# Checks of the softmax sums split by halves, and the flag of the fallback pass computed ahead of the gates

**Trace summary.** One profiled execution on the slowest core, in us unless ns is written; L12 is line 12 of the kernel. 1 busy time (PEld: TensorE's weight loads), 2 busy tenths in 40 slices (PEclk: granted clock), 3 DMA queues, 4 the chain that ended last, 5 costly groups with the idle time before them and its releaser, 6 DMA issues.

```text
span 122.0 us, 3634 instructions; the slowest of 8 cores (118.9 to 122.0 us)
## 1 busy us (share of the span) xinstructions
PE 104.9 (86%) x1506; PEld 56.1 (46%) x1508; DVE 69.8 (57%) x290; ACT 75.0 (62%) x94; POOL 21.6 (18%) x22
## 2 busy tenths in 40 slices
PE   5789949999699999989999989999999996867920
PEld 1144615744355456455456455456454552413720
DVE  6467678688556786337786333382830208777710
ACT  4011642630898977898977898978899997001300
POOL 8940380003505001500002500000000000031000
PEclk9999998699999999999999999999999999999995
DMA  2458600123457014300012400015200000000010
GB/s 67 64 109 244 234 0 0 32 51 81 94 137 162 5 26 90 70 0 8 0 27 62 88 5 0 5 23 110 45 0 5 0 5 0 5 0 0 3 48 3
DMA packets 7142, 5.82 MB, mean 48 GB/s; under 512 B 1092, under 2 KB 6484, under 8 KB 7124
## 3 DMA queue, kind: packets, MB, share of 16 engines
q1 hardware_dynamic: 6836, 5.43, 18.9%
q10 hardware_dynamic: 288, 0.14, 0.5%
HBM read 2.73 MB, written 0.13 MB: 23 GB/s over the span
## 4 chain that ended last, share of the span: by engine, by line
PE 59%; ACT 18%; DVE 9%; POOL 3%; DMA 3%; issue 3%; DVEq 0%; ACTq 0%
PE ps L524 18%; PE ps L540 16%; ACT probs L402 16%; PE ps L421 7%; PE ps L462 5%; DMA cols<-columns_dram 3%; PE ps L557 3%; PE ps L456 2%; POOL pair_root L321 1%; POOL tail_small L341 1%; PE ps L627 1%; PE ps L473 1%; DVE gl L985 1%; PE ps L429 1%; POOL small L321 1%
## 5 line engine op out<-in xcount | busy, mean ns | idle before, releaser
L402 ACT ACTIVATE probs<-ps 128x1024 f32<-128x1024 f32 x64 | 62.2, 1021 | 13.2 <-PE ps L524 12.2
L540 PE MATMUL ps<-probs,V_op 128*32 128x256 f32 x512 | 34.3, 385 | 0.6 <-ACT probs L402 0.5
L524 PE MATMUL ps<-Q_op,K_op 32*128 32x256 bf16 x768 | 26.7, 269 | 3.1 <-ACT probs L402 2.9
L524 PEld LDWEIGHTS ps<-Q_op,K_op 32*128 32x128 bf16 x768 | 17.6, 92 | 17.3 <-issue 13.4
L421 PE MATMUL ps<-ones_bf 128*128 128x512 bf16 x72 | 20.5, 431 | 3.1 <-DVE ones_bf L662 1.5
L540 PEld LDWEIGHTS ps<-probs,V_op 128*32 128x32 f32 x512 | 13.4, 109 | 13.4 <-issue 3.6
L421 PEld LDWEIGHTS ps<-ones_bf 128*128 128x128 bf16 x74 | 7.6, 108 | 13.2 <-issue 4.0
L321 POOL TENSOR_TENSOR small<-small,half 128x4 f32<-128x4 f32 x4 | 4.0, 1009 | 39.8 <-DVE small L709 39.8
L321 POOL TENSOR_TENSOR pair_root<-pair_in,half 128x8 f32<-128x8 f32 x4 | 6.5, 1637 | 4.7 <-DVE pair_in L724 4.7
L341 POOL TENSOR_TENSOR tail_small<-tail_small,half 128x2 f32<-128x2 f32 x1 | 0.8, 802 | 37.0 <-DVE tail_small L948 37.0
L462 PE MATMUL ps<-w_att_sb,vT 128*128 128x128 f32 x32 | 6.2, 331 | 0.0
(11 more groups left out here) (147 smaller groups left out, 109.5 us busy)
## 6 DMA issues: line engine op xcount, KB each, us to landing
K_op<-k_parts SPq DMA_DIRECT2D x24, 64.0 KB, 2.2
x_tm<-x_dram SPq DMA_DIRECT2D x4, 256.0 KB, 5.2
Q_op<-q_parts SPq DMA_DIRECT2D x12, 48.0 KB, 2.0
K_op<-k_parts SPq DMA_DIRECT2D x3, 128.0 KB, 2.7
wmod_sb<-wmod_dram SPq DMA_DIRECT2D x1, 256.0 KB, 5.9
w_att_sb<-w_att_dram SPq DMA_DIRECT2D x1, 192.0 KB, 4.7
wg_f<-wgt_dram SPq DMA_DIRECT2D x1, 192.0 KB, 2.7
wu_f<-wut_dram SPq DMA_DIRECT2D x1, 192.0 KB, 3.6
```

Source lines behind the costliest of these rows:

```text
L402: act.activation(probs[:, j % PROBS, :], score_slot(j), ACT.Exp).then_inc(S["exped"], 1)
L524: ins = pe.matmul(score_slot(2 * pair + i // 2)[:, i % 2, QT * k:QT * (k + 1)], K_op[rows, b, g, P * (t + k):P * (t + k + 1)], Q_op[rows, ...
L540: ins = pe.matmul(sums(g)[32 * i:32 * (i + 1), :], V_op[:, kt, VW * h:VW * h + 32], probs[:, (2 * pair + i // 2) % PROBS, at:at + QT], sta ...
```

**Old kernel.**

| | before |
|---|---|
| time, median of 3 | 123.49 us (123.47 to 123.7) |
| the profiled execution's own time | 123.74 us |
| its span on the slowest core (core 4) | 122.0 us |
| spans of the 8 cores | 118.9 to 122.0 us |
| busy on core 4: PE, ACT, DVE, POOL | 104.9, 75.0, 69.8, 21.6 us |
| chain that ended last, by engine | PE 59%, ACT 18%, DVE 9%, POOL 3%, DMA 3%, issue 3% |
| last exponential (L402) ends | 101.5 us |
| last instruction counted as busy (L999) starts | 116.82 us |

**Computes.**

```python
mod = (_silu(L0_c) @ L0_wmod).reshape(...)            # sa, ca, ga, sb, cb, gb
ga = (2 * (ga >= 0) - 1) * jnp.maximum(jnp.abs(ga), 0.25)
gb = (2 * (gb >= 0) - 1) * jnp.maximum(jnp.abs(gb), 0.25)
h = _layernorm(x, axis=-1) * (1 + ca) + sa
x = x + ga * _L0_attn_ref(h, W1, b1, W2, b2, Wq, Wk, Wv, Wo)
h = _layernorm(x, axis=-1) * (1 + cb) + sb
x = x + gb * _L0_ffn_ref(h, w_gate, w_up, w_down)

# in _L0_attn_ref
v = _log_map_approx(mu, x)
q, k, vv = (v @ Wq.T), (v @ Wk.T), (v @ Wv.T)          # 16 heads
sc = jnp.einsum('bhqd,bhkd->bhqk', q * gh, k) / jnp.sqrt(dh)
at = jax.nn.softmax(sc, axis=-1)
out = jnp.einsum('bhqk,bhkd->bhqd', at, vv) ... @ Wo.T
return _project_static(_project_static(mu) + out * 0.1)

# in _L0_ffn_ref
h = jax.nn.silu(gate) * up
return jnp.einsum('bsh,dh->bsd', h, wd)
```

**Change tried.** The four checks run twice on 128 columns instead of once on 256, with eight result columns in `ok`. Those of half 0 stand right after the copies of half 0's sums, ahead of the evacuation of half 1; those of half 1 stand where all the checks stood. The one-column matmul of the flag moves on TensorE from behind the down projection to ahead of the gates, and into bank 7; the comparison moves on VectorE from behind `attend(0)` to ahead of the first product with the gates. Ahead of the down projection TensorE waits for the flag, which has its place before that in every case.

```diff
--- before.py
+++ after.py
@@ -169,7 +169,7 @@
         pair_in, pair_root = (sb(n, [P, NB, 2, TPB]) for n in ("pair_in", "pair_root"))
         tail_small = sb("tail_small", [P, 4, NQ])
         spare_col = sb("spare_col", [P, 2])
-        ok = sb("ok", [P, 4])
+        ok = sb("ok", [P, 8])
         flag_f = sb("flag_f", [P, 4])
         one_c = flag_f[:, 3:4]
         flag_i = sb("flag_i", [P, 2], I32)
@@ -616,11 +616,16 @@
                     ins = pe.transpose(M_bank[:, P * t:P * (t + 1)], h2[:, t, :], ident_sb)
                 ins.then_inc(S["h2T_ps"], 1)
                 keep_warm(2, bank(7))
+                if p == 0:
+                    pe.wait_ge(S["flag_in"], 1)
+                    pe.matmul(bank(7)[0:1, 0:1], flag_f[:, 0:1], flag_f[:, 1:2], start=True, stop=True)\
+                        .then_inc(S["flag_ps"], 1)
                 pe.wait_ge(S["h2T_done"], p + 1)
                 for w, first, done in ((wg_f, 0, "gate_ps"), (wu_f, NM, "up_ps")):
                     for m in range(NM):
                         pe.matmul(bank(first + m)[:, 0:QT], w[:, P * m:P * (m + 1)], h2_T[:, :], start=True, stop=True)\
                             .then_inc(S[done], 1)
+                pe.wait_ge(S["flag_ready"], 1)
                 for m in range(NM):
                     pe.wait_ge(S["glu_done"], NM * p + m + 1)
                     for t in range(NQ):
@@ -628,10 +633,6 @@
                                         start=m == 0, stop=m == NM - 1)
                         if m == NM - 1:
                             ins.then_inc(S["down_ps"], 1)
-                if p == 0:
-                    pe.wait_ge(S["flag_in"], 1)
-                    pe.matmul(bank(2)[0:1, 0:1], flag_f[:, 0:1], flag_f[:, 1:2], start=True, stop=True)\
-                        .then_inc(S["flag_ps"], 1)
 
             attend(0)
             pe.wait_ge(S["flag_ready"], 1)
@@ -921,6 +922,15 @@
 
             tail = Chain(dve, S["tail"])
 
+            def check_sums(half):
+                tail.after()
+                for i, (of, at_, how) in enumerate(((den_T, 10.0 * SUM_FLOOR, ALU.is_gt), (num_T, BIG, ALU.is_le),
+                                                    (num_T, -BIG, ALU.is_ge), (den_T, BIG, ALU.is_le))):
+                    n = 4 * half + i
+                    tail.did(dve.tensor_scalar(junk[:, 0:P], of[:, half, :], at_, None, how, ALU.min,
+                                               accum_out=ok[:, n:n + 1]))
+                    tail.after()
+
             def attend(p):
                 for half in range(2):
                     placed_den, placed_num = bank(DEN_BANK[half])[:, 0:P], bank(NUM_BANK[half])[:, 0:P]
@@ -936,6 +946,8 @@
                     dve.tensor_tensor(att_T[:, half, :], placed_num, rec_T[:, half, :], ALU.mult).then_inc(S["norm"], 1)
                     tail.did(dve.tensor_copy(den_T[:, half, :], placed_den))
                     tail.did(dve.tensor_copy(num_T[:, half, :], placed_num))
+                    if p == 0 and half == 0:
+                        check_sums(0)
 
                 arg, x0, var, rs = (tail_small[:, i, :] for i in range(4))
                 dve.wait_ge(S["wo_ps"], p + 1)
@@ -970,14 +982,11 @@
                         tail.did(ins)
                 ins.then_inc(S["h2_done"], 1)
                 if p == 0:
-
-                    tail.after()
-                    for i, (of, at_, how) in enumerate(((den_T, 10.0 * SUM_FLOOR, ALU.is_gt), (num_T, BIG, ALU.is_le),
-                                                        (num_T, -BIG, ALU.is_ge), (den_T, BIG, ALU.is_le))):
-                        tail.did(dve.tensor_scalar(junk[:, :], flat(of[:, :, :]), at_, None, how, ALU.min,
-                                                   accum_out=ok[:, i:i + 1]))
-                        tail.after()
-                    dve.tensor_reduce(flag_f[:, 0:1], ok[:, 0:4], AX.X, ALU.min).then_inc(S["flag_in"], 1)
+                    check_sums(1)
+                    dve.tensor_reduce(flag_f[:, 0:1], ok[:, 0:8], AX.X, ALU.min).then_inc(S["flag_in"], 1)
+                    dve.wait_ge(S["flag_ps"], 1)
+                    dve.tensor_scalar(flag_i[0:1, 0:1], bank(7)[0:1, 0:1], P - 0.5, None, ALU.is_lt)\
+                        .then_inc(S["flag_ready"], 1)
 
                 for m in range(NM):
                     n = NM * p + m
@@ -995,9 +1004,6 @@
                     dve.tensor_tensor(y[:, t, :], bank(6 + t)[:, 0:D], x1[:, t, :], ALU.add).then_inc(S["y_ready"], 1)
 
             attend(0)
-            dve.wait_ge(S["flag_ps"], 1)
-            dve.tensor_scalar(flag_i[0:1, 0:1], bank(2)[0:1, 0:1], P - 0.5, None, ALU.is_lt)\
-                .then_inc(S["flag_ready"], 1)
             dve.wait_ge(S["flag_ready"], 1)
             with dve.If(dve.value_load(flag_i[0:1, 0:1], min_val=0, max_val=1)):
                 for h in range(H):
```

**Predicted.** The prediction took the chain through the half-1 evacuation, ending in TensorE's branch over the second pass, as the bound. It summed +1.2 (half-0 checks) + 0.4 (gates) - 0.6 (earlier flag load) = +1.0 us to 124.5 us, range 123.9 to 125.2.

**Outcome.** Run time went up by 1.2%.

| | before | changed |
|---|---|---|
| time, median | 123.48 us (123.19 to 123.7, 4 runs) | 125.05 us (124.43 to 125.46, 4 runs) |
| ratio to before, 95% interval | | 1.0117 (1.008 to 1.0154) |
| profiled execution's own time | 123.74 us | 125.46 us |
| its span on the slowest core | 122.0 us (core 4) | 123.6 us (core 0) |
| spans of the 8 cores | 118.9 to 122.0 us | 119.3 to 123.6 us |

The changed kernel is slower by 1.57 us. From here on, medians and mean spans leave out, as the ratios do, the executions in which the cores of a die ran longer at a lower granted clock than the others. A mean span is that of all eight cores over the executions kept.

What follows compares the result with a forecast made beforehand.

Steps and rivals of the forecast that it cites:

- the earlier flag load: End of TensorE: the load needs only the last down matmul, so it comes 0.6 us earlier.
- the granted clock: TensorE's longer hole before the half-1 placement: a fall of its clock would push the time up; no size given.
- The half-0 checks: VectorE ahead of the half-1 evacuation: four checks, 0.32 to 0.33 us apart, 1.3 us in all, delay it by 1.2 us.
- The flag ahead of the gates: TensorE ahead of the gates: the flag's small matmul takes 0.19 us and the gates come 0.4 us later.
- the jump sets the end: TensorE's branch over the second pass ends last: 3.74 us, up to 121.6 of the span's 122.0 us.
- the way to "not slower": TensorE's 3.74 us branch gets shorter by 1 us or more, giving 123.5 us; same 0.05, faster 0.04.
- The store's end lies well before the jump's: End of the kernel: VectorE's and the store's ends lie well before the end of TensorE's branch; no size given.

**Why the prediction was right, and where its steps missed.**

The prediction gave 124.5 us with a range of 123.9 to 125.2, against 123.49 us before; 125.05 us was measured, slower by 1.57 us, ratio 1.0117 (1.008 to 1.0154). Direction and range held. That the number came so close is in part luck: the earlier flag load gave back 1.2 us and not 0.6, and the granted clock, at nothing in the sum, took more than that difference away again. With filler matmuls in both of the holes that the change opens on TensorE the time was 123.74 us, outside the range that was forecast and not clear of no change.

**The main cause of the slowdown is that the four checks of half 0 stand ahead of the evacuation of half 1, on the chain that sets the end.** They delay it by 1.2 us (it started 0.15 us behind the copy before, 1.36 us behind it after), and TensorE's hole ahead of it grows from 0.60 to 1.80 us, behind which its granted clock fell on five of eight cores. With the checks by halves alone, and the flag left where it was, the kernel took 125.44 us, ratio 1.0145, and the mean span of the cores rose by 1.63 us; with the flag's move alone the ratio was 1.0016 (0.9976 to 1.0055) and the mean span fell by 0.29 us.

In the mean of the eight cores of the profiled executions, the stretch from the last exponential to the end grew by 0.94 us, from 20.30 to 21.24. Its parts are 1.20 of checks, 0.35 of gates held for the flag, 1.24 back at the end and 0.04 back between gates and y, 0.27 in all; and 0.69 of the clock, 0.34 of it behind the first hole and 0.35 in the gates. So the checks alone outweigh the whole slowdown, the earlier flag load pays most of them back, and what is left to see is for the larger part the clock.

Point by point:

1. *The half-0 checks cost 1.2 us (right).* The prediction took 0.32 to 0.33 us for each check of 128 columns, from 0.46 us for one of 256, and found a hole of only 0.15 us in front of the evacuation. Measured: 0.33 us apart, and 1.36 us in place of 0.15 between the copy of half 0's numerators and the evacuation, so 1.2 us.

2. *The flag ahead of the gates costs 0.4 us (right).* TensorE, in order, held the gates until the flag's column was reduced and multiplied. From the transposes of h2 to the gates it was 1.16 us before and 1.50 to 1.51 us after on every core: 0.35 us.

3. *The earlier flag load saves 0.6 us (mis-sized, it was 1.1 to 1.5 us).* The prediction let the load wait for the end of the last down matmul; its own two times for that, 117.0 and 116.51 us, are 0.5 us apart, a slip of 0.1. It does not wait: with the flag ready early, TensorE's sequencer loads it while the down projection is still under way, 0.51 to 0.85 us ahead of the first y addition, where it was 0.57 to 0.64 us behind it. From the first y addition to the end that took the mean of the cores from 5.41 to 4.17 us. That the jump sets the end was right. Made to load the flag after the y additions again, the changed kernel took 5.32 us there, and its mean span rose from 121.51 to 122.62 us. The branch itself took 3.3 to 3.9 us before and after, so the way to "not slower" that the prediction named, a jump shorter by 1 us, did not come.

4. *TensorE's granted clock left out of the sum (the step that failed).* The prediction named a fall of the clock in the longer hole only as something that could push the time up. In the profiled execution it happened in the tail of seven of eight cores, and of none before. Where VectorE checked half 0, TensorE stood idle for 1.80 us instead of 0.60 and then ran at a granted clock of down to 0.51 in the mean of the 4 us from 104 to 108, which cost 0.24 to 0.90 us on five cores. Core 2 lost the most. These are its lines (start us, duration us), and below them those of core 0, whose clock held here:

```profile
104.82 1.08 PE L571 MATMUL ps<-O_sb,fixed_sb 128*32 128x128 f32 x16 [1.80 <-DVE O_sb L940]
...
106.23 1.06 PE L421 MATMUL ps<-ones_bf 128*128 128x512 bf16 x2 [0.33 <-issue]
...
106.52 0.29 DVE L946 TENSOR_TENSOR att_T<-ps,rec_T 128x128 f32<-128x128 f32 x1
...
107.22 0.80 PE L578 MATMUL ps<-w_att_sb,att_T 64*128 64x128 f32 x4
```

```profile
106.04 0.29 DVE L946 TENSOR_TENSOR att_T<-ps,rec_T 128x128 f32<-128x128 f32 x1
...
106.39 0.49 PE L578 MATMUL ps<-w_att_sb,att_T 64*128 64x128 f32 x4 [0.42 <-DVE att_T L946]
```

   The placement took 1.08 us in place of 0.65, and the reciprocal behind it started 0.23 us later against it. The output projection of half 1 started 0.41 us behind the normalised values in place of 0.06, since filler matmuls (L421) at the low clock still ran in front of it. The projection itself took 0.80 us in place of 0.49, and VectorE went on 0.31 us later against its start. These three make up the 0.90 us: from there to the transposes of h2 both cores took 4.9 us, so the fillers further on cost nothing. On the other four cores the placement took 0.64 to 0.98 us, and the loss lies at one or more of the same three places.

   On two more cores, the slowest among them, the gates ran at the low clock after the wait for the flag, 5.69 and 5.70 us to the y additions in place of 4.35: 1.34 us. With six filler matmuls in the first hole, all eight cores needed 8.1 us from the evacuation to the transposes, and the ratio fell to 1.0054 (1.001 to 1.0098). With two more in the wait for the flag, no core lost clock in the tail and it was 1.0029 (0.9997 to 1.006), 123.74 us: about what the change costs without what the clock did. The Trainium skill, page "TensorE: Matmul & The Clock Gate", section "Part 1: The HAM clock gate (the "warmup" mystery)", has the clock at 1.2 or 2.4 GHz depending on how busy the engine has been. The trace agrees: the granted clock is 1.00 ahead of the hole, and where it falls behind it the stretch's mean comes down to 0.51.

5. *The store's end lies well before the jump's (wrong, without effect on the sum).* Before, the store of y was issued at 116.7 and 117.1 us, ahead of the branch at 117.9, and landed in 1.6 us. Changed, on the slowest core, the branch begins at 119.3 while the stores are issued at 119.3 and 119.7; the second landed only after 3.4 us, at 123.1, beside the end of the jump at 123.3. With TensorE's flag load held back until after the y additions it was 1.6 us again.

From the slowest core before (core 4) to the slowest one changed (core 0) the pieces add up: evacuation 0.91 us later (1.20 of checks, less 0.29 because the last exponential ended that much earlier on this core), gates 0.35 later, 1.34 of low clock in them, 1.20 back by the earlier load against y, 0.2 for a longer branch: 0.91 + 0.35 + 1.34 - 1.20 + 0.2 = 1.6 us, from 122.0 to 123.6.

What stays open: which core loses its clock in the gates, and whether the wait for the flag is the cause. It was on 2 of 8 cores of the changed kernel's profiled execution, on 1 of 8 each in three others with a wait for the flag there, and on none of the 16 cores with that wait filled, so the count speaks for the wait as the cause and is too small to prove it.

**What to carry to other kernels.**

Work on an engine that waits soon after is free only if it fits in the hole in front of the next instruction on the chain: 1.3 us of checks in a hole of 0.15 us cost 1.2 us. Where such work opens a hole on TensorE, count the clock too, and fill the hole with matmuls before judging the rest: here filling two holes of 1.80 and 0.52 us took the ratio from 1.0117 to 1.0029. At the end of a program look at the sequencers, not only at busy time: loading a flag early on the engine with the longest jump was worth 1.1 us of mean span, and 1.2 us from the first y addition to the end.

**What the runs showed of the hardware.**

- The compare-and-branch that jumps over the second pass took 3.3 to 3.9 us on TensorE, before and changed, but 45 ns on ScalarE and GpSimd and 76 ns on VectorE, in one program. The Trainium skill, page "Advanced Engine Details and Errata", section "Control Flow Timing", states about 108 ns for a compare-and-branch; TensorE's differs by a factor of thirty and more, and the measurement decides. What the time goes to was not tried; in the 3.9 us of the jump on the slowest core changed, two packets of 0.02 and 0.01 MB moved on DMA queues that the profile calls instruction.
- The second store of y (64 KB), issued 0.4 to 0.7 us after that jump began, took 2.5 to 3.4 us to land on the eight cores of the changed kernel, and the first, issued 0 to 0.3 us after it, 1.8 to 1.9 us; one issued 0.7 us or more ahead of the jump took 1.6 us. On all 40 cores of the five kernels whose flag was loaded early (the changed one, the two with fillers added to it, and the flag's move alone with and without them), the second store landed within 0.2 us of the jump's end, whether the jump took 3.3 or 4.1 us. The jump took as long where no store was on its way (3.3 to 3.9 us before, 3.3 to 3.8 with the flag load held back), so it is the store that waited; what it waited for is not shown.
- A fall of the granted clock need not follow every hole of the same length: the 1.80 us hole ahead of the half-1 placement was there on all eight cores of the changed kernel, and three of them kept a clock of 1.00 between 104 and 108 us.
